# A DLRM tower on one core: the last tile's pairs in two halves, the twelfth table picked for two tiles only, and one turn moved into the first Gram stage

### What is the reference?

```python
e = stack([tbl_f[ids[:, f]] for f in range(26)], axis=1)           # 512 x 26 x 128
combined = concatenate([dense[:, None, :], e], axis=1)             # 512 x 27 x 128
inter = einsum('bnd,bmd->bnm', combined, combined)[:, triu_i, triu_j]   # 351 pairs
h = concatenate([dense, inter, dense], axis=1)                     # 607 wide
h = maximum(h @ W_top1 + b_top1, 0)                                # 512
h = maximum(h @ W_top2 + b_top2, 0)                                # 256
y = h @ W_top3
```

### What does the change do?

The twelfth table (`HOT[-1]`) is picked for tiles 2 and 3 only; for tiles 0 and 1 its rows are gathered as a fifteenth field. The turn of tile 1's last group moves from behind the last pick of the first half into tile 0's Gram stage. Tile 3's Gram products, scratch, pairs and layers one and two go in two halves of 64 samples each, and its weights are used once for each half.

```diff
+def gathered_fields(t, F):
+    return ([HOT[-1]] if t < 2 else []) + cold_fields(F)
...
+    GATHERED = [gathered_fields(t, F) for t in range(B // P)]
+    halves_of = {t: (None,) if t < T - 1 else (0, 1) for t in range(T)}
...
+    def tables_of(p, h):
+        return (2 * p,) if (p, h) == (PAIRS - 1, 0) else (2 * p, 2 * p + 1)
+
     picks = [(2 * p + i, c, None) for p in range(WHOLE) for c in range(C) for i in (0, 1)]
-    picks += [(2 * p + i, c, h) for p, h in halved for c in range(C) for i in (0, 1)]
+    picks += [(s, c, h) for p, h in halved for c in range(C) for s in tables_of(p, h)]
...
-    BEHIND = {(1, 3): 0, (1, 7): 1, (2, 7): 2, (3, 3): 3, (3, 7): 4, (4, 3): 5, (4, 7): 6, (5, 7): 7}
+    BEHIND = {(1, 3): 0, (1, 7): 1, (2, 7): 2, (3, 3): 3, (3, 7): 4, (4, 3): 5, (4, 7): 6}
...
         work = []
         for k in range(0, 2 * GANGS, 2):
             work += [("pick", k // GANGS, 2 * (k % GANGS) + n) for n in range(4)]
             work += [("gram", k // GANGS, k % GANGS), ("gram", k // GANGS, k % GANGS + 1)]
+            if k == 0:
+                work += [("turn", 1, NG - 1)]
...
-        work += [("gram", 3, k) for k in range(GANGS)] + [("three", 1, 0)] + one(2)
-        work += [("dense", T - 1, o) for o in range(O1)] + rest(2)[:2] + one(3)[:1] + rest(2)[2:] + one(3)[1:] + rest(3)
+        work += [("gram", 3, 0), ("gram", 3, 1)] + [("three", 1, 0), ("one", 2, 0)] + [("gram", 3, 2), ("gram", 3, 3)] + one(2)[1:]
+        work += last_dense(0) + rest(2)[:2] + last_one(0) + rest(2)[2:] + last_two(0)
+        work += last_dense(1) + last_one(1) + last_two(1) + [("three", T - 1, 0)]
...
             for t in range(T):
-                for j, group in enumerate(groups):
+                for j, group in enumerate(groups[t]):
...
                     for f in group:
                         pool.indirect_dma_start(
-                            rows[:, t % RINGS, COLD.index(f), :], None, tables[f],
+                            rows[:, t % RINGS, GATHERED[t].index(f), :], None, tables[f],
...
+                samples = dense_t[:, t * P:t * P + P]
+                if half is not None:
+                    samples = samples.rearrange("d (s g) -> d s g", s=Q)[:, :, GH * half:GH * half + GH]
+                nc.tensor.matmul(layer_bank("one", t, o, half)[:, columns_of(half)], w1[:, 0, o * P:o * P + P], samples,
                                  start=True, stop=False)
...
                     for c in range(3):
-                        last = nc.tensor.matmul(bank, w1[0:R, 2 + c, oc],
-                                                pairs[:, t % 2, :, c * G:c * G + G],
+                        last = nc.tensor.matmul(bank[:, columns], w1[0:R, 2 + c, oc],
+                                                pairs_of(t, half)[:, :, c * wide:c * wide + wide],
                                                 start=False, stop=(c == 2))
...
-                        last = nc.tensor.matmul(bank, w2[:, c, oc], h1[:, t % 2, c, :],
+                        last = nc.tensor.matmul(bank[:, columns], w2[:, c, oc], h1[:, t % 2, c, columns],
                                                 start=(c == 0), stop=(c == O1 - 1))
```

More of the change, by code:

```diff
@@ L41, in dlrm_tower @@
     T = B // P
-    COLD = cold_fields(F)
+    GATHERED = [gathered_fields(t, F) for t in range(B // P)]
     S = len(HOT)
@@ L50, in dlrm_tower @@
     R = FULL + SHORT
+    GH = G // 2
+    halves_of = {t: (None,) if t < T - 1 else (0, 1) for t in range(T)}
     assert D == P and T == 4 and N == 27 and H1 == B and O2 == 2
@@ L55, in dlrm_tower @@
     SPLITS = 4
-    groups = [COLD[i:i + 4] for i in range(0, len(COLD), 4)]
-    NG = len(groups)
+    groups = [[fields[i:i + 4] for i in range(0, len(fields), 4)] for fields in GATHERED]
+    NG = len(groups[0])
+    assert all(len(group) == NG for group in groups)
     TABLES = 5
@@ L80, in dlrm_tower @@
     act_at = {u: n + 1 for n, u in enumerate(by_act)}
-    kept = [(s, None) for s in range(2 * WHOLE)] + [(2 * p + i, h) for p, h in halved for i in (0, 1)]
+    kept = [(s, None) for s in range(2 * WHOLE)] + [(s, h) for p, h in halved for s in tables_of(p, h)]
     kept_at = {u: n + 1 for n, u in enumerate(kept)}
-    BEHIND = {(1, 3): 0, (1, 7): 1, (2, 7): 2, (3, 3): 3, (3, 7): 4, (4, 3): 5, (4, 7): 6, (5, 7): 7}
-    EARLY = len(BEHIND)
-    assert list(BEHIND.values()) == list(range(EARLY)) and EARLY == 2 * NG and PAIRS == 6 and S % SPLITS == 0
+    BEHIND = {(1, 3): 0, (1, 7): 1, (2, 7): 2, (3, 3): 3, (3, 7): 4, (4, 3): 5, (4, 7): 6}
+    EARLY = 2 * NG
+    assert list(BEHIND.values()) == list(range(EARLY - 1)) and PAIRS == 6 and S % SPLITS == 0
     PARTS = [4, 4] + [2] * (S - 2)
@@ L126, in dlrm_tower @@
         dense_t = sb("dense_t", [P, B], F32)
-        rows = sb("rows", [P, RINGS, len(COLD), D], F32)
+        rows = sb("rows", [P, RINGS, len(GATHERED[0]), D], F32)
         table = sb("table", [P, TABLES, C, D], F32)
@@ L186, in dlrm_tower @@
         moved_dve = sem("moved_dve")
-        written = [sem(f"written{t}") for t in range(T)]
-        repacked = [sem(f"repacked{t}") for t in range(T)]
+        written = {(t, half): sem(f"written{t}_{half or 0}") for t in range(T) for half in halves_of[t]}
+        repacked = {(t, half): sem(f"repacked{t}_{half or 0}") for t in range(T) for half in halves_of[t]}
         w1_ready = sem("w1_ready")
@@ L199, in rest, with last_dense, last_one, last_two @@
             return [("two", t, 0), ("two", t, 1), ("three", t, 0)]
+        def last_dense(h):
+            return [("dense", T - 1, o, h) for o in range(O1)]
+        def last_one(h):
+            return [("one", T - 1, o, h) for o in range(O1)]
+        def last_two(h):
+            return [("two", T - 1, o, h) for o in range(O2)]
         work = []
@@ L208, in dlrm_tower @@
         work += [("turn", 3, 1), ("two", 1, 0), ("turn", 3, 2), ("turn", 3, 3), ("two", 1, 1)]
-        work += [("gram", 3, k) for k in range(GANGS)] + [("three", 1, 0)] + one(2)
-        work += [("dense", T - 1, o) for o in range(O1)] + rest(2)[:2] + one(3)[:1] + rest(2)[2:] + one(3)[1:] + rest(3)
+        work += [("gram", 3, 0), ("gram", 3, 1)] + [("three", 1, 0), ("one", 2, 0)] + [("gram", 3, 2), ("gram", 3, 3)] + one(2)[1:]
+        work += last_dense(0) + rest(2)[:2] + last_one(0) + rest(2)[2:] + last_two(0)
+        work += last_dense(1) + last_one(1) + last_two(1) + [("three", T - 1, 0)]
+        work = [u if len(u) == 4 else (*u, None) for u in work]
         layers = [u for u in work if u[0] in ("one", "two", "three")]
@@ L214, in dlrm_tower, with layer_bank @@
         in_turn = [u for u in layers if u[:2] != ("one", T - 1)]
+        turn_of = {u: n for n, u in enumerate(in_turn)}
         follows = {u: in_turn[n - 2] for n, u in enumerate(in_turn) if n >= 2}
-        def layer_bank(kind, t, o):
+        def layer_bank(kind, t, o, half=None):
             if (kind, t) == ("one", T - 1):
                 return turned[o][:].rearrange("d k b -> d (k b)")[:, 0:P] if o < 2 else gram[o - 2][:, 0:P]
-            return acc[in_turn.index((kind, t, o)) % 2][:, 0:P]
+            return acc[turn_of[kind, t, o, half] % 2][:, 0:P]
         def hot_bank(s, h):
@@ L233, in hot_samples, with hots_of, ids_of, used_with @@
             return slice(0, B) if h is None else slice(MIDDLE * h, MIDDLE * (h + 1))
-        def two_of_hots(s, c, h):
-            return one_hot[:, c, :, hot_columns(s, h)]
+        def hots_of(s, c, h):
+            return one_hot[:, c, 0:len(tables_of(s // 2, h)), hot_columns(s, h)]
+        def ids_of(s, h):
+            return ids_bc[:, s:s + len(tables_of(s // 2, h)), hot_samples(h)]
+        def used_with(s, c, h):
+            return used_at[tables_of(s // 2, h)[-1], c, h]
         def one_of_hots(s, c, h):
@@ L267, in gram_place @@
             t, k = divmod(g, GANGS)
+            if t == T - 1:
+                h, k = divmod(k, GANGS // 2)
+                half = gram_s[:, t % 2, :, :].rearrange("p m g -> p (m g)")[:, N * GH * h:N * GH * (h + 1)]
+                return half.rearrange("p (m i) -> p m i", m=N)[:, :, SPAN * k:SPAN * k + SPAN]
             return gram_s[:, t % 2, :, SPAN * k:SPAN * k + SPAN]
@@ L274, in load_hot_ids, with write @@
             queue.dma_start(ids_bc[:, a:b, :], src).then_inc(hot_ids_landed[i], 16)
-        def write(queue, t, samples):
-            queue.wait_ge(moved_act, GANGS // 2 * (t + 1))
-            queue.wait_ge(moved_dve, GANGS // 2 * (t + 1))
+        def write(queue, t, samples, half=None):
+            gangs = GANGS * t + (GANGS if half is None else GANGS // 2 * (half + 1))
+            queue.wait_ge(moved_act, gangs // 2)
+            queue.wait_ge(moved_dve, gangs // 2)
             for s in samples:
-                queue.dma_start(scratch[t, s], gram_s[G * s:G * s + G, t % 2, :, :].rearrange("p m g -> p (m g)")
-                                ).then_inc(written[t], 16)
@@ L284, in every @@
[L284 to L291, removed]
```

(147 more changed lines are left out.)

14 lines of the change are left out of this document (7 added, 7 removed).

### What does the profiler show before the change?

One profiled execution on the slowest core, in us unless ns is written; L12 is line 12 of the kernel. 1 busy time (PEld: TensorE's weight loads), 2 busy tenths in 40 slices (PEclk: granted clock), 3 DMA queues, 4 the chain that ended last, 5 costly groups with the idle time before them and its releaser, 6 DMA issues.

```text
span 103.0 us, 3583 instructions
## 1 busy us (share of the span) xinstructions
PE 97.4 (95%) x1560; PEld 87.9 (85%) x1560; DVE 65.2 (63%) x133; ACT 43.5 (42%) x73; POOL 59.3 (58%) x63
## 2 busy tenths in 40 slices
PE   4989999999999999899999999999999995999992
PEld 4956788888888889899999999999999894999990
DVE  4499999999999998994283311851244631232442
ACT  3699996999839629997121112001010010100000
POOL 3177877777777877887777777777777000000000
PEclk9999999999999999999999999999999999999999
DMA  2999999976827992221222743754226400143000
GB/s 63 318 314 321 407 392 377 329 252 146 336 86 212 441 373 74 61 51 25 57 51 57 229 109 73 200 117 105 57 61 221 94 7 0 32 153 70 1 0 0
DMA packets 8246, 16.15 MB, mean 157 GB/s; under 512 B 4388, under 2 KB 4391, under 8 KB 7975
## 3 DMA queue, kind: packets, MB, share of 16 engines
q1 hardware_dynamic: 5776, 11.30, 32.5%
q0 software_dynamic: 1792, 3.67, 13.8%
q10 hardware_dynamic: 662, 0.95, 2.5%
HBM read 14.15 MB, written 1.77 MB: 155 GB/s over the span
## 4 chain that ended last, share of the span: by engine, by line
PE 55%; POOL 27%; issue 9%; DMA 6%; DVE 1%; ACTq 1%
POOL rows L360 27%; PE gram L662 16%; PE acc L692 8%; PE acc L703 7%; PE acc L640 4%; PE acc L642 4%; PE turned L623 3%; DMA ids_i<-in_ids 3%; PE acc L673 3%; DMA rows<-in_tbl,ids_i 3%; PE turned L640 2%; PE turned L642 2%; PE turned L692 1%; PE gram L692 1%; PE acc L711 1%
## 5 line engine op out<-in xcount | busy, mean ns | idle before, releaser
L360 POOL DMA_INDIRECT rows<-in_tbl,ids_i x56 | 58.4, 1043 | 20.1 <-issue 16.8
L394 DVE TENSOR_SCALAR one_hot<-ids_bc,row_of 128x512 fp32r<-128x512 int16 (+1 forms) x55 | 32.9, 628 | 2.2 <-PE turned L642 1.6
L640 PE MATMUL turned<-one_hot,table_hi 128*128 128x512 f32 (+1 forms) x64 | 21.1, 349 | 0.4 <-DVE one_hot L394 0.4
L640 PE MATMUL acc<-one_hot,table_hi 128*128 128x512 f32 (+1 forms) x64 | 20.9, 345 | 0.0
L642 PE MATMUL turned<-one_hot,table_lo 128*128 128x512 f32 (+1 forms) x64 | 20.4, 337 | 0.0
L642 PE MATMUL acc<-one_hot,table_lo 128*128 128x512 f32 (+1 forms) x64 | 20.3, 337 | 0.0
L662 PE MATMUL gram<-vecs_t 128*27 128x27 f32 x1024 | 17.3, 227 | 1.3 <-issue 1.2
L662 PEld LDWEIGHTS gram<-vecs_t 128*27 128x27 f32 x1024 | 16.0, 150 | 2.6 <-issue 1.5
L406 DVE TENSOR_TENSOR table_lo<-table,table_hi 128x512 fp32r<-128x512 f32 (+1 forms) x28 | 16.6, 601 | 0.4 <-ACT table_hi L530 0.4
L593 ACT ACTIVATE gram_s<-gram 128x216 f32<-128x216 f32 x8 | 2.8, 354 | 30.3 <-PE gram L662 30.3
L640 PEld LDWEIGHTS turned<-one_hot,table_hi 128*128 128x128 f32 x64 | 12.1, 189 | 2.8 <-DVE one_hot L394 1.0
(11 more groups left out here) (53 smaller groups left out, 81.6 us busy)
## 6 DMA issues: line engine op xcount, KB each, us to landing
table<-in_hot SPq DMA_DIRECT2D x10, 512.0 KB, 5.9
w<-in_W_top SPq DMA_DIRECT2D x1, 1280.0 KB, 7.1
table<-in_hot SPq DMA_DIRECT2D x4, 256.0 KB, 3.5
ids_bc<-in_hot_ids SPq DMA_DIRECT2D x1, 1024.0 KB, 9.2
rows<-in_tbl,ids_i POOLq DMA_INDIRECT x56, 4.1
scratch<-gram_s SPq DMA_DIRECT2D x8, 108.0 KB, 2.1
scratch<-gram_s ACTq DMA_DIRECT2D x8, 108.0 KB, 2.3
pairs<-scratch SPq DMA_DIRECT2D x4, 156.0 KB
```

The costliest lines, as they stand in the source:

```text
L360: pool.indirect_dma_start(rows[:, t % RINGS, COLD.index(f), :], None, tables[f], bass.IndirectOffsetOnAxis(ap=ids_i[:, t, f:f + 1].bitcast ...
L394: nc.vector.tensor_scalar(two_of_hots(2 * p, c, h), ids_bc[:, 2 * p:2 * p + 2, hot_samples(h)], row_of[:, c:c + 1], None, ALU.is_equal).th ...
L640: nc.tensor.matmul(hot_bank(s, h), table_hi[:, s % SPLITS, c, :], picked, start=(c == 0), stop=False)
```

### How fast was the old version?

| | |
|---|---|
| time, median of 3 runs | 105.7 us (104.79 to 106.08) |
| profiled execution | 104.8 us, its span 103.0 us |
| TensorE matmul (PE) | 97.4 us busy, 95% of the span |
| TensorE weight load (PEld) | 87.9 us, 85% |
| VectorE (DVE), ScalarE (ACT) | 65.2 us, 43.5 us |
| GpSimd (POOL) | 59.3 us; its 56 gathers 58.4 us |
| granted TensorE clock | full in all 40 slices |

### Faster or slower?

The edit cost 5.4% of the run time.

The changed kernel took 111.09 us (median of four runs, 110.76 to 111.5) against 105.47 us before (104.79 to 106.08): the ratio is 1.054, with a 95% interval of 1.046 to 1.061. Ratios and intervals, here and in the table of the experiments, leave out runs more than 1.5% above the fastest of the same kernel, the medians do not, so a ratio is not the quotient of two medians.

The account below looks back on a forecast made before the run. TensorE, busy 95% of the span, was taken as the bound, with the gathers level with it in tile 3's stage. 105.7 + 2.4 (late gather) + 5.4 (halves) - 0.1 (evictions) = 113.4 us; predicted 113.2, between 109.5 and 114.6.

Parts of the forecast that it names:

- 64 columns save nothing: Tile 3's dense part, layers one and two: an instruction costs its weight load, 0.112 us, however few columns it moves.
- the last gather paces tile 3: Tile 3's last turn: two added gathers make the last one land 2.5 us later, at about 84.2 us; TensorE waits there.
- the saved picks do not reach the end: Tiles 0 and 1: 16 fewer picks save TensorE 1.9 us, but it waits for the last gather whatever it saved before.
- the halves remove no wait: Tile 3 behind its last turn: TensorE hardly idles and the scratch round trip is already hidden, so halving removes no wait.
- 5.4 us less 0.1: Tile 3's halves: 48 more instructions at 0.112 us add 5.4 us, less 0.1 for shorter evictions at the end.
- hardly an idle moment: From tile 3's last turn to the end, TensorE was said to have almost no idle time.
- The 2.4 us of the wait: Tile 3's last turn: waiting for the last gather starts tile 3's Gram products about 2.4 us late.

### Why was the prediction right on the loss and 2 us too high?

The main cause of the loss is that tile 3's dense part and layers one and two use their weights twice, for 64 samples each time: 48 instructions more at 0.112 us, 5.4 us. With tile 3's layers put back to 128 samples, and everything else of the change left in, the kernel took 106.59 us instead of 111.09, and the loss, each against the runs of the kernel before that were timed with it, fell from 5.6 to 1.5 us. The rest is the last gather, which two more gathers ahead of it delay.

- **That 64 columns save nothing** held. The forecast read it from an instruction of one column that took as long as one of 128, 0.112 us, and the traces have it: twelve instructions of 64 columns take 1.34 us, six of 128 columns 0.67. Each of these passes has 128 columns of weights loaded for it, and with 1, 64 or 128 columns moved the time is the same; that the load is what takes it is argued, as no run changed the weights. The Trainium skill gives a price for it on "TensorE: Matmul & The Clock Gate", in "LDWEIGHTS (loading the stationary operand)": a load takes its columns divided by 1.2, in ns, whatever the rows. By that an estimate for 128 columns is 107 ns, and this trace agrees, with 112 ns from one pass to the next; the record of a single load is longer, 192 ns in the mean, and these records overlap.
- **That the last gather paces tile 3** held. It issues 2.5 us later, and TensorE waits 1.9 us at tile 3's last turn where it hardly waited before. With the twelfth table picked again for all tiles, sixteen picks more for TensorE, the wait is gone and the kernel takes 109.27 us, 1.8 less.
- **That the saved picks do not reach the end** held, and not only because of the added gathers. With the picks left out and no gather in their place, TensorE was 2.1 us ahead in mid-kernel, lost 0.6 of that in an idle of 0.79 us inside tile 2's Gram products, and waited 1.39 us at tile 3's last turn; it came 0.3 us ahead to tile 3's Gram products. The gathers were level with TensorE before the change already, so shortening TensorE ahead of them could buy little.
- **That the halves remove no wait** was wrong, and it is the step that failed. The forecast put 5.4 us less 0.1 down for the halves, since TensorE had "hardly an idle moment" behind the last turn. But TensorE stood idle for 1.2 us inside tile 3's Gram products, and with these in two pairs, layer work between them, that idle is not there: from the start of those products to the end of the span the changed kernel took 4.4 us more, not 5.3. With the table picked again, the halves kept and the granted clock at 1.00, this stage took 4.1 us more, which is 5.3 less the 1.2. With tile 3's Gram products, scratch and layers all put back whole an idle of 1.15 us is back; with the layers alone put back whole it is not (107.51 us against 106.59, which the intervals do not resolve). What causes the idle stays open: no engine or semaphore of the trace releases it. The 1.2, the 1.15 and the 0.79 us each ended 1.5 to 1.6 us after the end of a 16 KB transfer of instructions, which points at the supply of instructions and does not show it. The split of the Gram products without the halved round trip wasn't tried.
- **The 2.4 us of the wait** came out as 1.9. The forecast let the last gather land 2.8 us after its issue, at 84.2 us; it landed after 2.46, at 83.83, and TensorE went on at 83.96. In the profiled execution some 0.4 us of slower clock behind the wait hid that difference up to the Gram products, and 0.2 more followed. The two runs of the changed kernel whose mean granted clock was 1.0 took 110.76 and 110.92 us, the two at 0.984 took 111.25 and 111.5; with tile 3 put back whole the runs do not lie in that order (107.23 and 107.8 us at 1.0, 106.59 and 108.28 at 0.984).

The sum of the forecast was 113.4 us, and 113.2 was put down with no term for the 0.2. Of the 2.3 us between that sum and 111.09, the idle is 1.2, the wait 0.5 and the lower time of the kernel before (105.47, not 105.7) 0.2; the 0.4 left is not resolved.

The two parts do not add up exactly: the gathered table alone costs a ratio of 1.025, the halves with the table picked 1.044, both together 1.054. In the spans of the profiled executions they are 2.4 and 4.1 us, and both together 6.7, or 6.0 without the 0.7 us of slower clock. The 0.5 us between 6.5 and 6.0 is about the wait of 0.45 us for tile 3's pairs, which the kernel with the gathered table and tile 3 whole has and the changed kernel has not.

### What carries over to other kernels?

Before halving a batch on TensorE, compare an instruction with few columns to one with many in the same trace: where both take the same time, the halves double the cost, and only a wait of that size on the path could pay for it. Before moving work from a busy engine to a stream that runs beside it, see when that stream's last item lands and who is there first; if the two are level, the move can cost up to one period for each item (here 1.9 us of the 2.5 of two gathers). And look through the chain for idle rows before writing that a stage has none.

### What did the runs show of the hardware that was not expected?

- An idle of 1.2 us lay inside 256 Gram instructions in a row (from 85.70 us before, and 1.15 us with tile 3 put back whole), on matmuls and weight loads together, with no DMA running. With 128 of them in a row and layer work behind them it was not there in tile 3 of the changed kernel, with tile 3's layers alone put back to 128 samples, and with the twelfth table picked for all tiles; but with the picks saved and no gather in their place 0.79 us of it lay inside 128 in tile 2. TensorE went on 1.5, 1.6 and 1.5 us after a 16 KB transfer of instructions had ended, at 85.40, 87.27 and 72.12 us.
- After a wait of 1.9 us TensorE's granted clock fell to 0.50 (1.2 GHz) in the profiled execution of the changed kernel, which cost about 0.7 us; two of its four runs have a mean clock of 0.984, two of 1.0. After a wait of 1.95 us with tile 3 put back whole it stayed at 1.00.
- The first 128 Gram instructions of tile 3 in the changed kernel ran at the granted clock of 0.50 and took 1.92 us, the next 128, at 1.00, took 1.91. Four instructions of layer three between them, most of them at 0.50, took 0.77 us where they took 0.54 before.
